# A graph layer kernel: one tile of every iteration fetched in single rows by two queues, into two slots

**Profiler page.** The page is one execution under the profiler, slowest core; times in us unless marked ns, Lnnn a source line. Parts: engine busy times, 40 slices in busy tenths (PEclk is TensorE's granted clock), DMA queues, the critical chain, the costliest instruction groups (busy, mean ns, idle before and its releaser), DMA issues.

```text
span 4277.0 us, 50360 instructions
## 1 busy us (share of the span) xinstructions
PE 3041.4 (71%) x9533; PEld 2026.6 (47%) x9533; DVE 1324.5 (31%) x2488; ACT 520.8 (12%) x941; POOL 2925.7 (68%) x3109
## 2 busy tenths in 40 slices
PE   9998877677767767776766666666666666666669
PEld 4445554444444444444444444444444444444447
DVE  6764322222122222222223232332323323233232
ACT  3441110000000000000001111111111111111110
POOL 0056777777777777777777777777777777777740
PEclk9998998888888888888888788888878888778789
DMA  8466444444444444444443343333333333333336
GB/s 224 158 218 182 143 144 132 141 142 146 132 141 147 134 139 141 137 126 137 136 132 112 114 114 112 114 114 112 115 114 111 114 114 115 111 114 114 111 91 173
DMA packets 255940, 568.86 MB, mean 133 GB/s; under 512 B 101653, under 2 KB 130965, under 8 KB 243414
## 3 DMA queue, kind: packets, MB, share of 16 engines
q0 software_dynamic: 147936, 404.16, 32.9%
q1 hardware_dynamic: 100722, 156.25, 10.7%
q10 hardware_dynamic: 7044, 6.40, 0.4%
HBM read 444.27 MB, written 122.30 MB: 132 GB/s over the span
## 4 chain that ended last, share of the span: by engine, by line
POOL 47%; PE 21%; issue 19%; DMA 6%; SPq 3%; DVE 3%; POOLq 0%; DVEq 0%; ACT 0%; ACTq 0%
POOL messages L603 47%; PE ps_q L1372 10%; PE ps_sum L1460 8%; DMA messages<-table,rows_now 5%; SPq L412 3%; PE ps_q L1657 2%; SPq L408 1%; DVE h_block L1151 0%; DVE rows_now L1076 0%; PE ps_q L1505 0%; DVE h_block L1157 0%; DVE carry L1159 0%; PE ps_tr L1358 0%; DMA messages<-table,edge_row 0%; POOLq L336 0%
## 5 line engine op out<-in xcount | busy, mean ns | idle before, releaser
L603 POOL DMA_INDIRECT messages<-table,rows_now x2930 | 2778.5, 948 | 899.3 <-issue 863.3
L1460 PE MATMUL ps_sum<-messages,onehot 128*128 128x256 f32 x6036 | 1925.7, 477 | 1136.8 <-DMA messages<-table,rows_now 1079.3
L1460 PEld LDWEIGHTS ps_sum<-messages,onehot 128*128 128x128 f32 x6036 | 1370.4, 236 | 1658.3 <-DMA messages<-table,rows_now 1158.1
L1372 PE MATMUL ps_q<-w_rel,x_t 128*128 128x512 f32 x1568 | 697.0, 598 | 0.6 <-ACT x_t L722 0.6
L1372 PEld LDWEIGHTS ps_q<-w_rel,x_t 128*128 128x128 f32 x1568 | 299.6, 194 | 338.4 <-issue 332.6
L915 DVE TENSOR_TENSOR table_out<-ps_q,bias 128x512 f32<-128x512 f32 x392 | 267.3, 690 | 612.0 <-PE ps_q L1372 607.5
L1151 DVE TENSOR_TENSOR h_block<-ps_sum,carry 128x256 f32<-128x256 f32 x98 | 41.6, 425 | 1317.7 <-PE ps_sum L1460 1317.7
L1077 DVE TENSOR_TENSOR onehot<-ps_tr,edge_col 128x2048 f32<-128x2048 f32 x196 | 449.1, 2291 | 0.0
L737 ACT ACTIVATE table_out<-table_out 128x512 f32<-128x512 f32 x392 | 246.4, 629 | 636.2 <-DVE table_out L915 636.2
L1157 DVE TENSOR_TENSOR h_block<-h_block,ps_sum 64x256 f32<-64x256 f32 x98 | 41.6, 424 | 744.1 <-PE ps_sum L1460 744.1
L722 ACT ACTIVATE x_t<-ps_x 128x192 f32<-128x192 f32 x97 | 26.9, 277 | 1243.1 <-PE ps_x L1358 1243.1
(11 more groups left out here) (186 smaller groups left out, 1229.4 us busy)
## 6 DMA issues: line engine op xcount, KB each, us to landing
table<-table_out SPq DMA_DIRECT2D x96, 1024.0 KB, 4.5
carried<-table SPq DMA_DIRECT2D x5632, 1.0 KB
messages<-table,rows_now POOLq DMA_INDIRECT x2930, 2.7
w_rel<-slice_weights_t SPq DMA_DIRECT2D x50, 256.0 KB, 3.6
slice_weights_t<-weights_t SPq DMA_DIRECT2D x49, 256.0 KB, 2.4
res<-in_x SPq DMA_DIRECT2D x12, 512.0 KB, 4.0
out<-table_out ACTq DMA_DIRECT2D x48, 128.0 KB, 3.2
res<-in_x SPq DMA_DIRECT2D x3, 1536.0 KB, 9.7
```

The source lines that it names most:

```text
L603: pool.indirect_dma_start(out=target, out_offset=None, in_=table, in_offset=bass.IndirectOffsetOnAxis(ap=rows, axis=0)).then_inc(semaphore ...
L1372: last = mm(ps_q[c][:, :], x_t[:, slot, k * P:(k + 1) * P], w_rel[:, k, c * bank:(c + 1) * bank], start=(k == 0), stop=(k == 1))
L1460: last = mm(ps_sum[h][:, 0:dim], onehot[:, h, t, :], source, start=(t == 0), stop=(t == tiles[-1]))
```

**Timings so far.**

| what | value |
|---|---|
| time, median of three (range) | 4281.73 us (4277.76 to 4287.48) |
| the profiled execution: its time, its span | 4278.78 us, 4277.0 us |
| busy: TensorE matmul, weight load, VectorE, ScalarE, GpSimd | 71%, 47%, 31%, 12%, 68% |
| share of the chain of waits: GpSimd's gathers, TensorE, issue, DMA, SP's queue | 47%, 21%, 19%, 6%, 3% |
| rows that SP fetches (`carried<-table`) | 5632 DMAs of 1 KB |
| GpSimd's gathers (`messages<-table,rows_now`) | 2930, landing 2.7 us after issue |
| stores of table blocks (`table<-table_out`) | 96 of 1024 KB, landing 4.5 us after issue |

**Computes.**

```python
def _rgcn_layer(x, W, b, src, dst, edge_type, num_nodes):
    xt = jnp.einsum('ni,rio->rno', x, W)              # 8 relations, 256 x 256 each
    msg = jax.nn.relu(xt[edge_type, src] + b)         # one row of 256 floats for each edge
    return jax.ops.segment_sum(msg, dst, num_segments=num_nodes)
...
x = x + _L0_gnn_ref(_layernorm(x), W0, b0, W1, b1, (src, dst), edge_type_8)     # two such layers
x = x + _L0_ffn_ref(_layernorm(x)[None], ...)         # softmax over slices, tokens, attention, output
```

**Change tried.** The last tile of every iteration from 9 to 47 in layer one, and of the iterations 1 to 47 in layer two, is now fetched in single rows. SP fetches rows 0 to 75 and ScalarE rows 76 to 127, each with its own semaphores. `carried` has two slots that the iterations use in turn, so a tile may be fetched from when the iteration two before it is done. ScalarE issues 16 of its rows in one place of its order and 36 in another. SP's order per iteration is 32 rows, a store of a table block (in layer one), 44 rows; in layer two the store of weights comes behind all 76. `iota_i` now shares memory with `stage`.

```diff
-    carried1, carried2 = (iters - first_carried) // 2, iters // 2
-    row_batch = 32
+    pairs1, pairs2 = (iters - 1 - first_carried) // 2, (iters - 2) // 2
+    carried1, carried2 = 2 * pairs1 + 1, 2 * pairs2 + 1
+    sp_rows, row_batch = 76, 32
...
-        carried = sb("carried", [P, dim])
-        rows_by_tile = sb("rows_by_tile", [iters // 2, P], I32)
+        carried = sb("carried", [P, 2, dim])
+        rows_by_tile = sb("rows_by_tile", [iters - 1, P], I32)
...
+        def carry_rows(queue, engine, layer, tile, slot, first, last, semaphore):
+
+            table = (table1, table2)[layer]
+            for batch in range(first, last, row_batch):
+                end = min(batch + row_batch, last)
+                listed = bass.at_runtime_partition(rows_by_tile[0:1, batch:end], tile)
+                _, rows = nc.values_load_multi_w_load_instructions(
+                    listed, engines=[engine], min_val=0, max_val=tab_blocks * P * rels,
+                    skip_runtime_bounds_check_because="eight times a node and a relation, as the other gathers take them")
+                for p, table_row in enumerate(rows, batch):
+                    queue.dma_start(carried[p:p + 1, slot, :], table[bass.ds(table_row, 1), :]
+                                    ).then_inc(semaphore[layer][slot], 16)
...
-            def carry_rows(layer, tile, first, last):
-
-                table = (table1, table2)[layer]
-                for batch in range(first, last, row_batch):
-                    listed = bass.at_runtime_partition(rows_by_tile[0:1, batch:batch + row_batch], tile)
-                    _, rows = nc.values_load_multi_w_load_instructions(
-                        listed, engines=[mybir.EngineType.SP], min_val=0, max_val=tab_blocks * P * rels,
-                        skip_runtime_bounds_check_because="eight times a node and a relation, as the other gathers take them")
-                    for p, table_row in enumerate(rows, batch):
-                        sp.dma_start(carried[p:p + 1, :], table[bass.ds(table_row, 1), :]).then_inc(s_carried[layer][p // (P // 2)], 16)
+            def fetch(layer, tile, slot, first=0, last=sp_rows):
+                if first == 0:
+                    sp.wait_ge(s_used[quads - 1], tile + layer * iters)
+                carry_rows(sp, mybir.EngineType.SP, layer, tile, slot, first, last, s_carried_sp)
 
...
-                def carry_half(layer, tile, half, uses=None):
-                    if uses is not None:
-                        sp.wait_ge(s_used[quads - 1], uses)
-                    carry_rows(layer, tile, half * P // 2, (half + 1) * P // 2)
-
-                def carry_tile1(m, load=None):
-                    for half in range(2):
-                        first_use = isinstance(m, int) and m == 0
-                        carry_half(0, m + first_carried // 2, half,
-                                   None if half or first_use else m * 2 + first_carried)
-                        if load and half:
-                            load()
-                        n = m * 2 + (first_carried - 2 + half)
+                kept = x[P - OFFSET:P - OFFSET + (blocks - 2) * P, :].rearrange("(k b p) d -> k p b d", b=4, p=P)
+
...
+                def load_kept(i):
+                    for h in range(HALVES):
+                        sp.wait_ge(s_used[h * half_quads], staged + 2)
+                    sp.dma_start(res_slots[:, bass.ds(i * (4 * dim), 4 * dim)].rearrange("p (b d) -> p b d", b=4),
+                                 kept[bass.ds(i, 1)].rearrange("a p b d -> (a p) b d")).then_inc(s_x_again, 16)
+
+                def carry_pair1(m, loads):
+                    for ahead in range(1, 3):
+                        tile = m * 2 + (first_carried + ahead)
+                        fetch(0, tile, ahead % 2, 0, row_batch)
+                        n = m * 2 + (first_carried - 3 + ahead)
                         store_table(n + tab_blocks, n, 0, table2)
-
-                with sp.Fori(0, first_carried - 2) as n:
+                        if loads and ahead == 2:
+                            load_kept(m)
+                        fetch(0, tile, ahead % 2, row_batch)
+
+                with sp.Fori(0, first_carried - 3) as n:
                     store_table(n + tab_blocks, n, 0, table2)
-                carry_tile1(0)
-                for h in range(HALVES):
-                    sp.wait_ge(s_used[h * half_quads], staged + 2)
-                kept = x[P - OFFSET:P - OFFSET + (blocks - 2) * P, :].rearrange("(k b p) d -> k p b d", b=4, p=P)
-                with sp.Fori(1, 13) as m:
-                    carry_tile1(m, lambda: sp.dma_start(
-                        res_slots[:, bass.ds((m - 1) * (4 * dim), 4 * dim)].rearrange("p (b d) -> p b d", b=4),
-                        kept[bass.ds(m - 1, 1)].rearrange("a p b d -> (a p) b d")).then_inc(s_x_again, 16))
-                with sp.Fori(13, carried1) as m:
-                    carry_tile1(m)
-                store_table(2 * tab_blocks - 2, tab_blocks - 2, 0, table2)
+                fetch(0, first_carried, 0, 0, row_batch)
+                store_table(first_carried - 3 + tab_blocks, first_carried - 3, 0, table2)
+                fetch(0, first_carried, 0, row_batch)
+                with sp.Fori(0, 12) as m:
+                    carry_pair1(m, True)
+                with sp.Fori(12, pairs1) as m:
+                    carry_pair1(m, False)
+                for n in range(tab_blocks - 4, tab_blocks - 1):
...
-                store_weights(0)
-                with sp.Fori(1, carried2) as m:
-                    for half in range(2):
-                        if half == 0:
-                            sp.wait_ge(s_used[quads - 1], m * 2 + (iters + 1))
-                        carry_rows(1, m, half * P // 2, half * P // 2 + row_batch)
-                        free_weights(m * 2 + (half - 2))
-                        carry_rows(1, m, half * P // 2 + row_batch, (half + 1) * P // 2)
-                        store_weights(m * 2 + (half - 1))
-                free_weights(iters - 3)
-                store_weights(iters - 2)
+                fetch(1, 1, 0)
+
+                def carry_pair2(m, first=False):
+                    for ahead in range(2):
+                        fetch(1, m * 2 + (2 + ahead), (1 + ahead) % 2, 0, row_batch)
+                        if not first or ahead:
+                            free_weights(m * 2 + (ahead - 1))
+                        fetch(1, m * 2 + (2 + ahead), (1 + ahead) % 2, row_batch)
+                        store_weights(m * 2 + ahead)
+
+                carry_pair2(0, first=True)
+                with sp.Fori(1, pairs2) as m:
+                    carry_pair2(m)
+                for k in range(2 * pairs2, iters - 1):
+                    free_weights(k - 1)
+                    store_weights(k)
...
-                gather_iteration(table1, first_carried, carries=True)
-                with pool.Fori(0, carried1 - 1) as m:
-                    gather_iteration(table1, m * 2 + (first_carried + 1))
-                    gather_iteration(table1, m * 2 + (first_carried + 2), carries=True)
+                with pool.Fori(first_carried, iters - 1) as i:
+                    gather_iteration(table1, i, carries=True)
...
-                gather_iteration(table2, iters + 1, carries=True)
-                with pool.Fori(0, carried2 - 1) as m:
-                    gather_iteration(table2, m * 2 + (iters + 2))
-                    gather_iteration(table2, m * 2 + (iters + 3), carries=True)
+                with pool.Fori(1, iters - 1) as i:
+                    gather_iteration(table2, i + iters, carries=True)
...
-            def ffn_block(k):
+            def ffn_block(k, beside=None):
 
                 root(k + blocks)
+                if beside:
+                    beside[0](k)
                 act.wait_ge(s_logits, k + 1)
                 copy_transposed(k + 2 * blocks, 0, ps_x)
                 exponentials(k, main)
+                if beside:
+                    beside[1](k)
                 copy_weights(k, main, k)
 
...
+                def fetch(layer, tile, slot, first, last):
+                    carry_rows(act, mybir.EngineType.Activation, layer, tile, slot, first, last, s_carried_act)
+
+                mid_rows = P - 16
+
+                def end_table_block(k, finish=None, begin=None):
                     act.wait_ge(s_tr_first, k)
                     copy_first_rows(0, ps_x)
+                    if finish is not None:
+                        fetch(0, k + 1, finish, mid_rows, P)
                     for c in range(banks):
                         relu(k + (tab_blocks - 1), c, 0)
                     act.wait_ge(s_tr, k + (blocks + 1))
                     act.wait_ge(s_tab_mm[banks - 1], k + tab_blocks)
                     copy_other_rows(0, ps_x)
-
-                with act.Fori(1, iters) as k:
+                    if begin is not None:
+                        act.wait_ge(s_used[quads - 1], k + 2)
```

(96 more changed lines are left out.)

**Estimate beforehand.** SP was to become the bound in layer one, 82.3 us per two iterations over GpSimd's 77.8. From 4282 us, +50 in layer one and -22 in layer two gave 4310 us, between 4228 and 4352, slower at 0.65.

**Effect.** Change in run time: +1.2%.

The changed kernel takes 4337.07 us (median of four, 4329.11 to 4339.61), the one before beside it 4282.24 us: a ratio of 1.0124, interval 1.0107 to 1.0142. It is slower by 55 us. The profiled execution has a span of 4334.4 us, 57.4 more than before.

A forecast was written before the change was run, and what follows sets the result against it.

The forecast's parts named there:

- Gathers saved: GpSimd, both layers: 19 gathers fewer in layer one and 23 in layer two, 42 at 1.255 us, 53 us.
- Layer one, forecast +50: SP's 82.3 us per two iterations against 79.1 now: 19 x (82.3 - 79.1) = 61 us, less about 11 absorbed.
- The lag that the slots and an early store absorb: Layer one: a first lag of SP, about 11 us, that two slots and an early store hide.
- Layer two, forecast -22: SP at 79 us per two iterations, hardly over 77.8; slots absorb most, 22 of 29 us of gathers saved remain.
- The other side: SP's gaps behind a store and at the turn shrink, SP stays under 77.8 us: 4229 us; faster given 0.27.
- That 104 rows in two iterations fit into its idle time: ScalarE: its 104 single rows per two iterations should fit into that engine's long idle stretches.

**Why the prediction was right.**

**The main cause.** SP, which issues single rows one at a time, became the bound. In layer one its 152 rows, six readings of the list, two stores of 1 MB and a turn of the loop take 83.5 us for two iterations, GpSimd's 62 gathers 77.8, and the queue had no wait left. Moving eight of its rows per tile to ScalarE in layer one, with the same number of DMAs in all, took the kernel from 4337 to 4248 us; the kernel before takes 4281 to 4284. That is the number that shows it. How SP holds the others back is seen in VectorE's waits for the table stores that SP issues: 3.6 us before, 881.6 with the change, 3.6 with the eight rows moved.

The granted clock of TensorE fell too, from 0.855 to 0.832 over the whole execution, and stood at 0.845 with the eight rows moved. It is not the cause: SP's 83.5 us hold no work of TensorE and no wait for it.

**Gathers saved.** 42 gathers at 1.255 us, 53 us, was right: GpSimd's count fell from 2930 to 2888 at 949 ns each. With twelve of SP's rows per tile made one DMA in both layers, so that GpSimd is the bound again, the kernel takes 4233 us, 49 under the one before, with 6 us lost ahead of the first sums.

**Layer one, forecast +50, measured +61.5** (by VectorE's second add: 15.3 us late at iteration 9, 76.8 at iteration 47). The mechanism was as forecast, a full queue on SP, and two sizes were off in opposite directions. SP's work for two iterations was put at 82.3 us, from 70.4 for 128 rows and 24 rows more at 0.45; it measured 83.5. The lag that the slots and an early store absorb was put at 11 us. At 83.5 us against the 78.8 of before, 37 iterations would lose 87 us; 73 were lost, so 14 were absorbed, and 12 more came back in iteration 47. That the forecast is as near as 11 us is in part this offset.

**Layer two, forecast -22, measured -17.** SP's two iterations were put at 79 us and measured 80.0. The slots absorbed this for 30 iterations, while SP's head start fell from 31 to 6 us. Then TensorE waited 90 us in 15 iterations for single rows and 138 us for the normalised block, which comes late when SP frees the weights late. With SP relieved in layer two as well, both waits were gone and the kernel took 16 us less.

**Ahead of the first sums, forecast 0, measured +14 in the profiled execution.** This term was missing. Twice as many list columns are stored as single 4-byte elements while the first gathers run, and that took 31.6 us instead of 17.3. With 24 columns iteration 0 was 1.3 us late instead of 14.3. In four other profiles with 48 columns the store took 22.5 to 25.9 us and the loss was 6 to 9 us, and with 24 columns the kernel's time fell by only 6 us, which its interval does not separate from none. So what this term is worth in the medians stays open. The Trainium skill, "DMA: Bandwidth & Descriptors", Specifications, puts the smallest transfer for full rate at 512 bytes. The trace agrees in kind, for elements of 4 bytes: from 380 to 400 us the share of the DMA engines was 1.15 to 1.36 with 48 columns and 0.85 with 24, and they moved 44 to 122 GB/s against 125. Where full rate begins no run here shows.

**The sum.** +50 - 22 = +28 was forecast, 4310 us; 61.5 - 17 + 15 - 2 = +57 was measured in the profiled execution and 55 in the medians. The direction and the mechanism were right and the time lay in the range, but the loss was about twice the one forecast. Of the 29 us between, 15 stood ahead of single rows, 11 in layer one and 5 in layer two, less the 2 that came back.

**The other side.** It was said that the gaps behind a store and at the turn might shrink when SP no longer waits for the relu, for 4229 us. They did not: 4.35 us behind a store (4.4 before) and about 3 at a turn (6.2 and 3.3 us from a weights store to the next row, by turns). The price of a row did not change with a second queue at work: 32 rows took 13.4 us, and before 64 took 28.9 with one reading of some 2.2 us among them.

**ScalarE.** That 104 rows in two iterations fit into its idle time was right: with 120 in layer one the kernel was at 4248 us, and with ScalarE's share made two DMAs a tile it stayed at 4330. "DMA: Bandwidth & Descriptors" of the Trainium skill, section "Issuing engines are not separate DMA queues", says that a second issuing engine saves only the time that it takes to issue, and calls that usually small beside the DMA. The trace agrees with the first: the same DMAs, eight of them per tile issued by the other engine, took 89 us less. Here it is not small: 128 rows at 0.42 us are 54 us of issuing in an iteration of 39 to 42 us.

**What to carry to other kernels.**

Work taken off the bounding engine must be priced on the engine that gets it, as a full cycle: rows, readings into registers, the gap behind a large store and the turn of the loop, in us per iteration, beside the bound. An issuing queue counts as idle in a busy table and can be full; in the timeline it is full when nothing stands between its operations, and eight rows of 1 KB more or fewer per iteration then decided 2% of the time. With 68 and 60 rows in layer one instead of 76 and 52, the same change makes the kernel 36 us faster than the one before instead of 55 slower. A lag of about 1 us per iteration hid behind two slots for 30 iterations of layer two, so the pace is read late in a loop.

**What the runs showed of the hardware.**

- A DMA of one row of 1 KB costs its issuer about 0.42 us on SP (13.4 us for 32) and 0.41 on ScalarE (14.9 us for 36), and no more when both issue: 13 rows took SP 5.1 us before, 12 took it 4.7 after. The DMA instruction is 0.23 us of it; the rest is two register operations and the gaps between. One DMA of twelve rows takes the issuer 0.31 us.
- Where a loop turns back, SP loses about 3 us (6.2 us from a weights store to the next row at a turn, 3.3 without). Packets of instructions rose from 226 to 436. The Trainium skill, "Runtime: NRT & Kernel Launch", section "Instruction fetch mechanics", says that a taken branch out of the loaded pages waits for a fetch; that this is what the 3 us are was not tested.
- Behind a 1 MB store SP's next row came 4.4 us later, behind a 256 KB store 2.9 us, both with one reading of the list between. What the other 1.5 us are stays open.
